# A graph network's first sweep with two pipeline turns fewer and its norms' inverse roots moved from GpSimd to VectorE

### Which function is being tuned?

```python
x = x + gnn0(layernorm(x))   # 3125 nodes of 256, 50000 edges, 8 relations: relu(segment_sum + bias)
x = x + ffn0(layernorm(x))   # shared MLP + top 2 of 4 small experts
x = x + gnn1(layernorm(x))   # segment_sum of h[src] + rel[type] over the edges, then a GRU cell
x = x + ffn1(layernorm(x))   # 256 -> 1024 gelu, argmax of 8 experts, 1024 -> 256
```

### What does the change do?

The norms of the first sweep are done in the turn of their sum: VectorE computes the inverse root itself, by a shift, a subtraction and three Newton steps of three operations, each waiting for the one before. The pipeline of the first sweep has 4 stages behind the gathers where it had 6. Aggregate's second half and the candidate product follow the second sums group, where they followed the third. GpSimd's power is gone from both sweeps.

```diff
 # first sweep: stages of a turn; a block leaves 5 turns after its gathers, not 7
-            sweep, agg, norm_1, ffn, mix, norm_2, out = stages
+            sweep, agg, ffn, mix, out = stages
-        turns(pe, turn, 6, tail=1)
+        turns(pe, turn, 4, tail=1)
 # gpsimd, both sweeps: only gathers are left
-                if p == 1 and (stages[2] or stages[5]):
-                    g.wait_ge(varied, has_var.reg)
-                    has_var.up()
-                    g.tensor_tensor(m.rstd[:, :], m.mv[:, :, 1], m.half_neg[:, :], ALU.pow).then_inc(rooted, 1)
 # vector: new, for column k (0: after aggregate, 1: after mix)
+def inverse_root(stage, v, m, columns):
+    bits = m.mv[:, :, 1].bitcast(I32)
+    guess, root = m.rstd[:, :].bitcast(I32), m.rstd
+    for k in columns:
+        stage(v.tensor_scalar(guess[:, k:k + 1], bits[:, k:k + 1], 1, None, ALU.logical_shift_right))
+    stage(None)
+    for k in columns:
+        stage(v.tensor_scalar(guess[:, k:k + 1], guess[:, k:k + 1], -1.0, float(0x5f3759df), ALU.mult, ALU.add))
+    stage(None)
+    for _ in range(3):
+        for k in columns:
+            y = root[:, k:k + 1]
+            stage(v.tensor_scalar(m.half[:, k:k + 1], y, m.mv[:, k, 1:2], y, ALU.mult, ALU.mult))
+        stage(None)
+        for k in columns:
+            stage(v.tensor_scalar(m.half[:, k:k + 1], m.half[:, k:k + 1], -0.5, 1.5, ALU.mult, ALU.add))
+        stage(None)
+        for k in columns:
+            y = root[:, k:k + 1]
+            stage(v.tensor_scalar(y, y, m.half[:, k:k + 1], None, ALU.mult))
+        stage(None)
...
+        def norm_factors(stage, k):
+            stage(None)
+            stage(v.bn_aggr(m.mv[:, k, :], m.stats[:, k, :]))
+            stage(None)
+            stage(v.tensor_scalar(m.mv[:, k, 1:2], m.mv[:, k, 1:2], EPS, None, ALU.add))
+            stage(None)
+            inverse_root(stage, v, m, (k,))
 # vector, in a turn of the first sweep
             gate_step(v.tensor_scalar, prob, expo, m.gcol[:, 2:3], None, ALU.mult, wait=False)
+            if agg:
...
+                agg_stage(v.bn_stats(m.stats[:, 0, :], m.x[:, one(i - 2), :]))
             if mix:
...
...
             if more:
                 s.one_hots(v, i + 1, 0)
             if agg:
+                norm_factors(agg_stage, 0)
+                v.tensor_scalar(flat(m.hn1), m.x[:, one(i - 2), :], m.mv[:, 0, 0:1], m.rstd[:, 0:1],
+                                ALU.subtract, ALU.mult).then_inc(norm1, 1)
...
             if more:
                 s.one_hots(v, i + 1, 1)
             if mix:
                 v.tensor_tensor(xm, xm, flat(m.ps[:, L3, 2 * P:2 * P + D]), ALU.add).then_inc(x_mix, 1)
+                mix_stage(v.bn_stats(m.stats[:, 1, :], m.x[:, one(i - 4), :]))
+                norm_factors(mix_stage, 1)
+                v.tensor_scalar(flat(m.hn2), m.x[:, one(i - 4), :], m.mv[:, 1, 0:1], m.rstd[:, 1:2],
+                                ALU.subtract, ALU.mult).then_inc(norm2, 1)
-            if norm_1 or norm_2:
-                v.wait_ge(rooted, root.reg)
...
 # tensor, in a turn of the first sweep
             if sweep:
                 s.sums(pe, 1)
+            if agg:
+                aggregate(1, alone=not out)
+            if out:
+                candidate(i, agg)
             if mix:
...
             if sweep and not last_sweep(i):
                 s.sums(pe, 2)
-            if agg:
-                aggregate(1, alone=not out)
-            if out:
-                candidate(i, agg)
 # vector, second sweep: between the third windows and the normalisation
-                v.wait_ge(rooted, root.reg)
+                stage(None)
+                inverse_root(stage, v, m, [0])
```

More of the change, by code:

```diff
@@ L121, in allocate @@
     m.zeros = sb("zeros", [P, 1])
+    m.half = sb("half", [P, 2])
+    m.past_ring = sb("past_ring", [P, 2])
     m.ps = ctx.enter_context(nc.psum_tensor("ps", [P, 8, 512], F32))
@@ L754, in sem @@
         return ctx.enter_context(nc.semaphore("f_" + name))
-    (loaded, setup, copied, agg_half, x_agg, x_mix, st_step, varied, rooted, norm1, norm2, turned1, turned2, in_tT, in_hT, logit_task,
+    (agg_norm, mix_norm, loaded, setup, copied, agg_half, x_agg, x_mix, norm1, norm2, turned1, turned2, in_tT, in_hT, logit_task,
      l1_task, a1_done, l2_task, a2_done, g_step, exped, wt_task, wt_done, spread, weighted, l3_task,
      keyed, whn_in, gh_task, gh_out) = (
-        sem(s) for s in ("loaded", "setup", "copied", "agg_half", "x_agg", "x_mix", "st_step", "varied", "rooted", "norm1", "norm2",
+        sem(s) for s in ("agg_norm", "mix_norm", "loaded", "setup", "copied", "agg_half", "x_agg", "x_mix", "norm1", "norm2",
                          "turned1", "turned2", "in_tT", "in_hT", "logit_task", "l1_task", "a1_done", "l2_task",
@@ L795, in turn @@
                 sp.wait_ge(norm2, ready.reg)
-                sp.dma_start(io["h_table"][at(i - 7), :], m.hn2).then_inc(stored, 16)
+                sp.dma_start(io["h_table"][at(i - 5), :], m.hn2).then_inc(stored, 16)
                 ready.up()
-            if out and not first(i, 8):
+            if out and not first(i, 6):
                 sp.wait_ge(gh_out, ghr.reg)
-                sp.dma_start(io["gh_table"][at(i - 8), :], m.ghs).then_inc(gh_stored, 16)
+                sp.dma_start(io["gh_table"][at(i - 6), :], m.ghs).then_inc(gh_stored, 16)
                 ghr.up()
@@ L810, in turn @@
                 s.indices(sp, i + 1, halves=1 if isinstance(i, int) and i == NIT - 2 else 2)
-        turns(sp, turn, 6, tail=2)
+        turns(sp, turn, 4, tail=2)
         sp.wait_ge(gh_out, NB)
@@ L820, in gpsimd @@
         s.walk_gather(g)
-        has_var = Level(g, "f_has_var", 1)
         def turn(i, stages):
@@ L830, in turn @@
                     s.gather_rows(g, 2 * p)
-                if p == 1 and (stages[2] or stages[5]):
-                    if isinstance(i, int) and i == NIT:
-                        g.wait_ge(s.summed, s.ring_free.reg)
-                    g.wait_ge(varied, has_var.reg)
-                    has_var.up()
-                    g.tensor_tensor(m.rstd[:, :], m.mv[:, :, 1], m.half_neg[:, :], ALU.pow).then_inc(rooted, 1)
                 if sweep:
                     s.gather_rows(g, 2 * p + 1)
-        turns(g, turn, 6, tail=1)
+        turns(g, turn, 0, tail=1)
+        g.wait_ge(s.summed, s.ring_free.reg)
+        g.tensor_tensor(m.past_ring[:, 0:1], m.half_neg[:, 0:1], m.half_neg[:, 0:1], ALU.mult)
     def tensor(pe):
@@ L867, in candidate @@
                 ghfree.up()
-            if isinstance(i, int) and i == 7:
+            if isinstance(i, int) and i == 5:
                 pe.wait_ge(whn_in, 16)
@@ L873, in candidate @@
                     mm = pe.matmul(m.ps[:, AG, D + c * P:D + (c + 1) * P], m.whn[:, f, c * P:(c + 1) * P],
-                                   m.hT[:, f, at(i - 7)], start=(f == 0), stop=(f == 1))
+                                   m.hT[:, f, at(i - 5)], start=(f == 0), stop=(f == 1))
             mm.then_inc(agg_half if agg else gh_task, 1)
         def turn(i, stages):
-            sweep, agg, norm_1, ffn, mix, norm_2, out = stages
+            sweep, agg, ffn, mix, out = stages
             if sweep:
@@ L884, in turn @@
                 pe.transpose(m.ps[0:NE0 + 1, L1B, 2 * P:3 * P], m.w5, m.ident[:, :]).then_inc(wt_task, 1)
-            if (ffn or out) and not first(i, 8):
+            if (ffn or out) and not first(i, 6):
                 pe.wait_ge(in_hT, t2free.reg)
@@ L912, in turn @@
             if ffn:
-                if not first(i, 5):
+                if not first(i, 4):
                     pe.wait_ge(a2_done, l2free.reg)
@@ L935, in turn @@
                 s.sums(pe, 1)
+            if agg:
+                aggregate(1, alone=not out)
+            if out:
+                candidate(i, agg)
             if mix:
-                if not first(i, 6):
+                if not first(i, 5):
                     pe.wait_ge(x_mix, l3free.reg)
@@ L979, in scalar @@
                 ("l1", 1), ("a1free", 1), ("lg", 2), ("e2", 6), ("l2", 1), ("a2free", 1), ("wtfree", 1),
-                ("gha", 6), ("ghl", 1), ("ghf", 16)))
+                ("gha", 4), ("ghl", 1), ("ghf", 16)))
         s.count_walk(act, covered)
@@ L1016, in turn @@
                 t2.up()
-                act.activation(m.hT[:, :, at(i - 7)], m.ps[:, TR, D:2 * D].rearrange("p (c n) -> p c n", c=2),
+                act.activation(m.hT[:, :, at(i - 5)], m.ps[:, TR, D:2 * D].rearrange("p (c n) -> p c n", c=2),
                                ACT.Copy).then_inc(in_hT, 1)
@@ L1049, in turn @@
                     ghl.up()
-                if not first(i, 8):
+                if not first(i, 6):
                     act.wait_ge(gh_stored, ghf.reg)
@@ L1062, in turn @@
                 ins.then_inc(a2_done, 1)
-        turns(act, turn, 6, tail=1)
+        turns(act, turn, 4, tail=1)
     def vector(v):
[L1066 to L1069, removed]
```

(78 more changed lines are left out.)

### What does the profiler show before the change?

The page is one execution under the profiler, slowest core; times in us unless marked ns, Lnnn a source line. Parts: engine busy times, 40 slices in busy tenths (PEclk is TensorE's granted clock), DMA queues, the critical chain, the costliest instruction groups (busy, mean ns, idle before and its releaser), DMA issues.

```text
span 1412.6 us, 27212 instructions
## 1 busy us (share of the span) xinstructions
PE 1220.7 (86%) x8404; PEld 1063.7 (75%) x8404; DVE 570.3 (40%) x2008; ACT 359.2 (25%) x979; POOL 886.6 (63%) x935
## 2 busy tenths in 40 slices
PE   4367788888988898878888999999999999669996
PEld 4245677767776777757788999999999999558886
DVE  6334455555445555341233344443443443332221
ACT  8001222222223222350012222222222223302221
POOL 2677777777777776017767777777777770014442
PEclk9567899999899999985678999999999999859999
DMA  8421122222222222133333444444444442475552
GB/s 253 124 53 51 50 56 66 65 56 63 64 56 65 65 57 58 35 116 97 106 86 110 137 135 131 142 128 136 145 123 138 145 124 74 136 263 183 182 187 91
DMA packets 94027, 153.64 MB, mean 109 GB/s; under 512 B 33377, under 2 KB 64556, under 8 KB 93840
## 3 DMA queue, kind: packets, MB, share of 16 engines
q0 software_dynamic: 37504, 102.29, 25.0%
q1 hardware_dynamic: 56464, 50.61, 11.3%
HBM read 123.66 MB, written 28.77 MB: 108 GB/s over the span
## 4 chain that ended last, share of the span: by engine, by line
PE 42%; POOL 24%; issue 14%; DMA 9%; DVE 5%; ACT 1%; DVEq 1%; POOLq 0%; ACTq 0%; SPq 0%
POOL work L517 12%; POOL region L517 11%; PE ps L1741 8%; DMA region<-h_table,src_now 5%; PE ps L856 4%; PE ps L1351 3%; PE ps L551 3%; DMA work<-g_table,src_now 3%; PE ps L1354 3%; PE ps L544 2%; PE ps L930 2%; PE ps L1727 2%; PE ps L873 2%; PE ps L1375 2%; PE ps L1296 2%
## 5 line engine op out<-in xcount | busy, mean ns | idle before, releaser
L517 POOL DMA_INDIRECT region<-h_table,src_now x392 | 392.9, 1002 | 122.9 <-issue 122.9
L517 POOL DMA_INDIRECT work<-g_table,src_now x392 | 384.6, 981 | 119.1 <-issue 112.9
L551 PE MATMUL ps<-region 128*128 128x48 f32 x1568 | 223.4, 291 | 28.6 <-DMA region<-h_table,src_now 27.0
L544 PE MATMUL ps<-work 128*128 128x128 f32 x784 | 156.0, 322 | 102.4 <-DMA work<-g_table,src_now 75.7
L551 PEld LDWEIGHTS ps<-region 128*128 128x128 f32 x1568 | 208.9, 208 | 41.2 <-DMA region<-h_table,src_now 32.3
L544 PEld LDWEIGHTS ps<-work 128*128 128x128 f32 x784 | 114.4, 206 | 142.8 <-DMA work<-g_table,src_now 93.8
L647 DVE TENSOR_TENSOR region<-region,ps 128x128 f32 x392 | 112.8, 288 | 220.5 <-PE ps L544 155.8
L856 PE MATMUL ps<-work 128*128 128x256 f32 x400 | 115.1, 439 | 2.5 <-ACT work L994 2.5
L1741 PE MATMUL ps<-region,work 128*128 x512 | 116.5, 381 | 0.0
L653 DVE TENSOR_TENSOR region<-region,ps 128x96 f32 x98 | 24.9, 255 | 203.8 <-PE ps L556 198.3
L1741 PEld LDWEIGHTS ps<-region,work 128*128 128x128 f32 x512 | 95.6, 192 | 11.9
(11 more groups left out here) (237 smaller groups left out, 1707.4 us busy)
## 6 DMA issues: line engine op xcount, KB each, us to landing
rows<-work SPq DMA_DIRECT2D x25, 512.0 KB
region<-in_Wd SPq DMA_DIRECT2D x8, 1024.0 KB, 11.8
work<-g_table,src_now POOLq DMA_INDIRECT x392, 2.5
region<-h_table,src_now POOLq DMA_INDIRECT x392, 2.8
work<-in_xT SPq DMA_DIRECT2D x5, 640.0 KB, 9.2
h_table<-work SPq DMA_DIRECT2D x25, 128.0 KB, 1.8
gh_table<-edges SPq DMA_DIRECT2D x25, 128.0 KB, 2.2
region<-gh_table SPq DMA_DIRECT2D x25, 128.0 KB
```

Of the source, the lines that this page charges most:

```text
L517: g.indirect_dma_start(self.ring[:, j, :], None, self.table, bass.IndirectOffsetOnAxis(ap=self.m.src_now[:, j:j + 1], axis=0)).then_inc(se ...
L544: mm = pe.matmul(m.ps[:, k % 2, (j % SG) * P:(j % SG + 1) * P], self.ring[:, j, :], m.hot0[:, j % (2 * SG), :], start=True, stop=True)
L551: pe.matmul(m.ps[:, k % 2, c * GWIN:(c + 1) * GWIN], self.ring[:, j, c * P:(c + 1) * P], m.hot1[:, j, :], start=(j % SG == 0), stop=(j % S ...
```

### How long did it take before?

| what | value |
|---|---|
| time, median of 3 runs | 1417.46 us |
| profiled execution, its own time / span | 1415.01 us / 1412.6 us |
| PE, DVE, ACT, POOL busy, share of the span | 86%, 40%, 25%, 63% |
| stretch 250 to 500 us, first sweep (21.3 us a turn): PE busy | 219.4 us |
| same stretch: PE idle until a gather landed | 28.1 us |
| same stretch: DVE busy; idle until sums (L544) | 128.6 us; 62.8 us |
| a turn's end on DVE: fourth windows, one-hots, mix sum begin at | 381.26, 382.77, 383.37 us |
| third sums group ends on PE; DVE done with its windows, gates, one-hots | 395.66 us; 398.16 us |
| spread on PE (L941); one sums group when its tiles are there | 0.6 to 0.7 us; 1.06 us |
| last gather issued in the first sweep; first of the second | 556.38 us; 630.52 us |
| drain turns begin at | 568.1, 582.5, 596.9, 606.9, 616.9, 622.7 us |
| second sweep, 900 to 1160 us: PE busy; POOL busy | 256.4 of 260 us; 198.0 us |
| GpSimd's power in the second sweep (L1278) | x25, median 555 ns |

### What was expected?

A turn-to-turn loop of 22.5 us through VectorE's norms was to bound the first sweep, over GpSimd's 20.2. Full turns +24, first five -5, drain +3, second sweep -2: together +20 us, so 1437 us, from 1404 to 1460.

### Faster or slower?

New time over old: 1.1248, so slower.

The changed kernel took 1591.45 us (median of 4 runs, 1590.68 to 1593.2) against 1416.71 us before: a ratio of 1.1248 (95% interval 1.12 to 1.1296), 175 us slower.

What follows compares the result with a forecast made beforehand.

Steps and rivals of the forecast that it cites:

- The length of the loop: First sweep: VectorE's 12.4 us and TensorE's 9.8 us, with handover 22.5 us a turn, against 21.3 before.
- TensorE's part at the full clock: First sweep, from the mix norm's transpose to the end of the third sums: 9.8 us.
- The price of a dependent step: First sweep's norms on VectorE: eleven dependent small steps at about 0.2 us, so 2.4 us for each norm.
- VectorE's half of the loop: First sweep, from the end of the third sums through both norms to the normalised mix: 12.4 us.
- The count: First sweep: 20 full turns, each 1.2 us longer, give +24 us.
- the gain of the first five: First sweep: the first five turns run without the loop, for -5 us.
- The floor: First sweep: GpSimd's own time without the power, about 20.2 us a turn.
- the prediction's way to 1385 us: First sweep's loop stays under GpSimd's 20.2 us: 25 turns give 1.1 us each, the drain 6; faster had chance 0.25.
- The drain: After the first sweep: turns of 10 and 2 us go, full turns grow from 14.4 to about 18 us; +3 us.
- The second sweep: GpSimd's 0.56 us power goes, TensorE waits about 0.7 us a turn for the fourth sums' windows; about -2 us.

### Why the prediction had the side right and the size wrong

The prediction was 1437 us, slower by 20; it is 1591 us, slower by 175. By the profiled executions, about 75 us of what was missing lie in the first sweep, 37 in its drain, and 47 in the second sweep and its drain. The cause that it named holds: with both norms in the turn of their sum, a block's mix norm must be complete before TensorE can go on in the very next turn, and TensorE's next sums feed VectorE again. That closes a loop from turn to turn, and this loop, no longer GpSimd, sets the first sweep. It is the main cause of the loss. With the three Newton iterations left out, and all else of the change kept, the kernel took 1379.7 us, 212 us less, and the first sweep's gathers 503.8 us instead of 611.7. With the old, longer pipeline and the Newton steps on a VectorE that is even busier (170 us of 250 against 151), they took 506.7 us. With only the new order of aggregate's second half and the candidate product put back the kernel took 1582.3 us, so the order is at most a small part. The loss in the first sweep needs both: long norms, and a pipeline that waits for them in the next turn.

**The length of the loop** was given as 22.5 us; a turn took 26.6 us. TensorE's part at the full clock was right: 9.8 us were given, and 9.6 measured. Two terms were too small, and they are the step of the prediction that failed in the first sweep.

- The price of a dependent step. The prediction took 0.2 us a step from a pair of gate steps (other steps of one element a partition on VectorE) 0.19 us apart, and 2.4 us for eleven (eleven times 0.2 is 2.2). In the changed kernel the eleven steps take 3.8 us (409.06 to 412.86 us in its timeline), so the two norms of a turn are 2.8 us longer: VectorE's half of the loop, from the end of the third sums to the end of the mix norm, is 15.2 us and not 12.4. The gate steps raise their awaited level ahead of the wait, the norm's steps behind it, so there every step waits for a register addition too. With only that addition moved ahead of the wait, an iteration took 0.75 us instead of 1.02, the turn 23.6 us, and the kernel 1544.7 us. The other part is the pointer operands (operands of one element a partition that are read from memory): the step with two of them takes 273 ns against 154 for one without. The Trainium skill (VectorE: DVE Perf Modes, Rules for kernel authors) advises to save operations and not semaphores in a chain of VectorE's. No run here took waits away and kept the steps; the place of the register instruction at the wait was worth about 0.09 us a step.
- TensorE's clock, left out of the sum. TensorE waits twice in a turn, about 3.3 and 2.1 us, and the granted clock from 250 to 500 us is 0.83 where it was 0.95. The dense layer behind the second wait takes up to 5.16 us instead of 2.92, and it lies in the loop: in that turn TensorE's part is 12.4 us, not 9.6. With extra products that filled most of the two waits the clock was 0.98 and the turn 24.9 us, with more work in it, so the clock was worth 1.7 us of the 26.6. The Trainium skill (TensorE: Matmul & The Clock Gate, HAM oscillation) describes a kernel whose array falls back to the lower clock in the DMA wait of every round and starts each round cold. This trace agrees for most turns, with a wait for VectorE in the DMA's place: the layer took 4.5 to 5.2 us in 11 of 14 turns and 2.92 in the other three.

**The count** of 20 full turns was a little high, and so was the gain of the first five (5 us given). By the gathers' starts, 18 turns took 5.3 us more each, where 1.2 were given, which is 96 us. The six before them took 2 us less together. The sweep grew by 94.2 us.

**The floor** was sound too: GpSimd alone was put at 20.2 us a turn without its power; without the iterations a turn took 20.7 us, and with the old pipeline and the Newton steps 20.8. A loop under this floor, the prediction's way to 1385 us, is what shorter norms give. That the kernel without iterations took nearly that, 1379.7 us, is luck: its first sweep gained 14 us and its drain lost 7, where 27 and 6 of gain were given, and the second sweep gained 27.

**The drain** was expected to cost 3 us net, with full turns of 18 us, which was too low; it cost 39.6. Its full turns took 23.3 us (the mix norm's transposes start at 660.97 and 684.26 us) against 14.4, and the granted clock over the whole drain was 0.75 against 0.96. Without the iterations its first three took 17 to 19 us, so the 18 us fit short norms only. Two turns fewer are no gain when the same dependent work is in the rest: even without iterations the drain was 81.1 us against 74.1, at a granted clock of 0.80.

**The second sweep** was the step with the wrong sign: about -2 us expected, +31.6 measured, and +13.5 in its drain, which was left out. The wait was put in the wrong place and too short. The prediction placed TensorE's wait at the fourth sums' windows, at 0.7 us. It came at the normalised block itself, in the changed kernel's second sweep:

```profile
1040.91 0.25 DVE L655 TENSOR_TENSOR region<-region,ps 128x96 f32 x1 [4.16 <-PE ps L558]
...
1041.26 0.15 DVE L742 TENSOR_SCALAR rstd<-mv 128x1 int32<-128x1 int32 x1
...
1044.87 0.41 DVE L1542 TENSOR_SCALAR work<-x,mv,rstd 128x256 f32 x1
...
1045.42 0.66 PE L1330 MATMUL ps<-ident,work 128*128 128x128 f32 x2 [1.74 <-DVE work L1542]
...
1046.01 3.09 PE L1342 MATMUL ps<-region 128*8 128x128 f32 x16
```

The third windows are added at 1040.91, the eleven steps and the normalisation follow, and TensorE's transposes (L1330) waited 1.74 us for them; the logits behind (L1342) take 3.09 us. Before, they took 1.92 us:

```profile
946.74 1.92 PE L1318 MATMUL ps<-region 128*8 128x128 f32 x16
```

TensorE was 97% busy there before, so each such wait is lost time, and the clock falls as well. The same stretch of that sweep, before and after (PE, PEld, DVE, ACT, POOL busy, then granted clock):

```profile
700.00:1160.00 460.00, 445.16 (x3813) 414.40 (x3813) 179.94 (x580) 117.51 (x363) 345.28 (x357) 0.96 0.43 129
```

```profile
834.00:1325.00 491.00, 454.99 (x3764) 414.22 (x3765) 217.04 (x793) 114.50 (x358) 330.50 (x334) 0.91 0.40 120
```

With the iterations left out this sweep took 508.8 us: 58 us less than in the changed kernel and 27 us less than before the change. There as well the length of the norm decides. The 27 us are a gain that the prediction had too low. With the power gone from GpSimd, TensorE's waits for gathers fell from 12.9 us (700 to 1160 us before) to 0.6, and it was busy for 432.7 of 434 us.

**What stays open.** With the additions moved ahead of the waits TensorE's wait for the norm in the second sweep fell from 33.3 to 12.8 us in all, but a new wait of 18.1 us came up behind the logits, for ScalarE. All its idle time fell only from 36.0 to 31.2 us, and the sweep took 592.7 us instead of 567.1, at a lower granted clock:

```profile
762.00:1280.00 518.00, 486.79 (x3777) 458.64 (x3777) 217.09 (x792) 114.91 (x362) 335.55 (x336) 0.86 0.38 114
```

The logits were fast again (279 ns a record on average, where they took 376), but a product further on went from 291 to 360. Why the clock fell further with two shorter waits in a turn than with one longer wasn't tried.

### What carries over to other kernels?

Before stages of a pipeline are merged, write down the loop that the merger closes: all that lies from a result to its use one turn later, on every engine in turn, against the turn of the engine that sets the pace now. Here a chain of tiny dependent steps was free while its result was used a turn later (VectorE busy for 170 us of 250, a turn of 20.8 us). Once the next turn needed it, it cost its length in the loop, plus the clock that TensorE lost while it waited (26.6 us a turn). Price such a step by a row with the same operands and the same instructions between wait and work, and try register additions ahead of the wait: that took 55 us off the first sweep here, though the second grew by 26.

### What did the runs show of the hardware?

- A VectorE step of one element a partition took 154 ns with constants, 214 ns with one pointer operand, 273 ns with two. The gap from its end to the next dependent step was about 0.04 us with the register addition ahead of the wait, and 0.13 us with it between wait and step.
- Two independent chains side by side cost less than twice one: in the kernel with the old pipeline an iteration of both blocks took 1.11 us (382.53 to 383.64), against 0.75 us for one block where the additions also stand ahead of the waits.
- With waits of 2 to 3 us, twice in a turn of 26.6 us in which TensorE is 77% busy (192.0 of 250 us), the granted clock was 0.83; ten products of 128x128x128 in each of them brought it to 0.98 and made the kernel 37 us faster.
- The granted clock doesn't follow the length of the waits alone: in the second sweep 31.2 us of idle time, in two waits a turn, went with 0.86, and 36.0 us, nearly all in one wait a turn, with 0.91.
